# A selective-scan layer and a routed expert layer on one core: a tail written anew, and small norm work and POOL's readouts moved

## The edit

Three things are changed.

**In the batch loop**: the three small instructions leave DVE. ACT negates the means (a 4-column activation in `scales_x` and in `scales_x1`) and makes `keep`; POOL multiplies the two shifts (`shifts_x` at step 30, `shift_x1` at step 16). POOL's `read_state` of step s-1 now stands after the `scan_input` of step s (`BEHIND = 1`). The running counts start at zero in each tile of 128 tokens: the count matmul is four products of 128 columns, `cnt` is one bf16 tile, and ACT's copy of the tiles' ends is gone.

**The last batch after the scan** has code of its own on PE, ACT and DVE, spread over the eight PSUM banks: copies shared by ACT and DVE, gelu, sigmoid and silu read PSUM directly, the norm is split between ACT and DVE, and the routing (top 8, weights, counts) comes before most of the shared expert. The counts of the first 124 tiles are loaded (2 MB) while the last scan ends, those of the last four after the last batch's counts are stored. A bf16 matmul sums the tile counts (`add_counts`); per group of four experts two DVE comparisons (`sets`), eight ACT shifts (`shift_counts`) and eight bf16 matmuls (`pick_rows`) bring each slot's row of counts to PSUM, where DVE finds the tokens (`tokens`). No counts are gathered by POOL.

**The experts** are written out without a loop and worked in pairs. Rows are gathered six ahead, eight buffers each for rows, weights and results. ACT scales with the weight (`weigh`), DVE's work is `fold` and `add_joint`. For a pair, DVE compares the tokens of the even with those of the odd expert (`match`, after PE's `turn_rel`), a matmul (`join`) adds the odd expert's common rows to the even one's, and the odd one's are sent to the pad. So the two scatters of a pair are issued together, and the pair waits once for the pair before. A pair's `down` comes one expert later on PE. The weights of an expert are one DMA of 384 KB in place of two.

The diff, cut to its core:

```diff
-                sp.dma_start(at(counts_v, q), cnt[h][:, :]).then_inc(counts_stored, 16)
-                if isinstance(q, int) and q == B - 1:
-                    sp.wait_ge(counts_ready, B)
-                    sp.dma_start(ends.rearrange("(e t) -> e t", t=TILES), tile_ends[:, :]).then_inc(ends_stored, 16)
+                sp.dma_start(at(counts_v, q), cnt[:, :].rearrange("e (i k) -> e i k", i=NT)).then_inc(counts_stored, 16)
...
-                sp.dma_start(ewd[r], d).then_inc(e_weights[r], 16)
...
-            store_out(B - 1)
-            with sp.Fori(1, E // ER) as it:
-                for r in range(ER):
-                    weights(it * ER + r, r)
+            sp.wait_ge(end_out, 2)
+            sp.dma_start(out_v[B - 1], outb.rearrange("p (i d) -> p i d", i=NT)).then_inc(out_stored, 16)
+            for e in range(ER, E):
+                weights(e, e % ER)
...
+            def shifts_x(k):
+                pool.wait_ge(scales0_ready, 5 * k + 3)
+                pool.tensor_tensor(shift[:, 0:2, :], rstd[:, 0:2, :], mv[:, 0, :, 0].unsqueeze(1).broadcast_to([P, 2, NT]),
+                                   ALU.mult).then_inc(scales0_ready, 1)
+
+            def shift_x1(k):
+                pool.wait_ge(scales2_ready, 4 * k + 3)
+                pool.tensor_tensor(shift[:, 2, :], rstd[:, 2, :], mv[:, 1, :, 0], ALU.mult).then_inc(scales2_ready, 1)
...
+                    if post and s == SHIFT2:
+                        shift_x1(b - 1)
+                    if s == SHIFT0 and not (isinstance(b, int) and b + 2 >= B):
+                        shifts_x(b + 2)
...
-                    if s in ON_POOL:
-                        read_state(b, h, s)
-
+                    if s - BEHIND in ON_POOL:
+                        read_state(b, h, s - BEHIND)
+                    elif post and s < BEHIND and NS + s - BEHIND in ON_POOL:
+                        read_state(b - 1, 1 - h, NS + s - BEHIND)
...
+            def gather(e):
+                pool.wait_ge(in_ready, e // EG + 1)
+                wait(pool, e_res, e // 2 - ER // 2 + 1)
+                pool.indirect_dma_start(out=got[e % ER], out_offset=None, in_=table,
+                                        in_offset=bass.IndirectOffsetOnAxis(ap=row_in[:, e:e + 1], axis=0))\
+                    .then_inc(e_gathered[e % ER], 16)
...
-            for e in range(E - IR, E):
-                expert(e, e % IR)
+            for u in range(E // 2):
+                for e in (2 * u, 2 * u + 1):
+                    if e + AHEAD < E:
+                        gather(e + AHEAD)
+                pool.wait_ge(out_ready, 2 * u // EG + 1)
+                pool.wait_ge(e_res, u + 1)
+                wait(pool, e_scattered, 32 * u)
+                for e in (2 * u, 2 * u + 1):
+                    scatter(e)
             pool.wait_ge(e_scattered, 16 * E)
...
-                act.wait_ge(scales0_ready, 4 * k + 1)
+                act.activation(mv[:, 0, :, 0:1], mv[:, 0, :, 0:1], ACT.Identity, scale=-1.0).then_inc(scales0_ready, 1)
+                act.wait_ge(scales0_ready, 5 * k + 1)
                 act.activation(rstd[:, 0:2, :], rstd[:, 0:2, :], ACT.Exp, scale=-0.5).then_inc(scales0_ready, 1)
+                act.wait_ge(scales0_ready, 5 * k + 3)
+                act.activation(keep[:, :], rstd[:, 0, :], ACT.Identity, bias=1.0).then_inc(scales0_ready, 1)
...
-                act.wait_ge(made, MADE)
-                act.activation(cnt[h][:, :], pobank[0:E, :], ACT.Identity, bias=cnt[1 - h][:, L - 1:L])\
...
-                act.copy(tile_ends[:, bass.ds(q * NT, NT)], cnt[h][:, P - 1:L:P]).then_inc(counts_ready, 1)
+                act.copy(cnt[:, :], pobank[0:E, :]).then_inc(post_read, 1)
...
+                    act.wait_ge(bounds, 3)
+                if i == 0:
+                    wait(act, rows_picked, g - 1)
+                one = tile_counts[:, e * P:e * P + P - 1]
+                act.activation(plus[g % 2][:, i, 0:P - 1], one, ACT.Identity, bias=starts[:, e:e + 1])
+                act.activation(minus[g % 2][:, i, 0:P - 1], one, ACT.Identity, bias=back[:, e:e + 1], scale=-1.0)\
...
+                act.wait_ge(e_o, e + 1)
+                wait(act, e_scattered, 32 * (e // 2 - ER // 2 + 1))
+                act.activation(res_e[e % ER], ps[:, 4 + e % 2, 0:DM], ACT.Identity,
+                               scale=got[e % ER][:, DM + e:DM + e + 1]).then_inc(e_scaled, 1)
+
...
-                    gate(it * ER + r, r)
-                    copy_rows(it * ER + r + 1, r + 1)
-            for e in range(E - ER, E):
-                gate(e, e)
+            for e in range(E + 1):
+                if e < E:
+                    gate(e)
                 if e + 1 < E:
                     copy_rows(e + 1, e + 1)
+                if e > 0:
+                    weigh(e - 1)
+                if e + FOUND * EG < E:
+                    shift_counts(e + FOUND * EG)
 
         @block.tensor
...
+            def pick_rows(g):
+                pe.wait_ge(shifted, EG * g + EG)
+                pe.wait_ge(sets_ready, g + 1)
+                wait(pe, picked_read, g)
+                for i in range(EG):
+                    pe.matmul(ps[:, 6, i * P:(i + 1) * P], from_start[g % 2][:, i, :], plus[g % 2][:, i, :],
+                              start=True, stop=False)
+                    m = pe.matmul(ps[:, 6, i * P:(i + 1) * P], from_stop[g % 2][:, i, :], minus[g % 2][:, i, :],
+                                  start=False, stop=True)
+                m.then_inc(rows_picked, 1)
+
+            def turn_rel(g):
+                pe.wait_ge(rel_ready, g + 1)
+                wait(pe, same_ready, g)
+                for k in range(EG // 2):
+                    e = EG * g + 2 * k
+                    m = pe.transpose(ps[:, 1, k * P:(k + 1) * P], rel[:, e:e + 1].broadcast_to([P, P]), ident[:, :])
+                m.then_inc(rel_turned, 1)
...
             turn_rows(0, 0, 0)
-            experts(0, 0, ER + 1)
-            with pe.Fori(1, E // ER - 1) as it:
-                experts(it * ER, it, ER + 1)
-            experts(E - ER, E // ER - 1, ER)
+            for e in range(E + 3):
+                if e < E:
+                    gate_up(e)
+                if e + 1 < E:
+                    turn_rows(e + 1, 0, 0)
+                if 0 < e <= E:
+                    down(e - 1)
+                if e % 2 == 1 and e >= 3:
+                    join((e - 3) // 2)
+                g = e // EG + FOUND
+                if g < E // EG and e % EG == EG - 1:
+                    pick_rows(g)
+                if e in (0, 2):
+                    turn_rel(e // 2 + 1)
+                if FOUND < g <= E // EG and e % EG == 1:
+                    turn_rel(g - 1)
...
-
-            def shifts_x(k):
-                dve.wait_ge(scales0_ready, 4 * k + 2)
-                dve.scalar_tensor_tensor(shift[:, 0:2, :], mv[:, 0, :, 0].unsqueeze(1).broadcast_to([P, 2, NT]), -1.0,
-                                         rstd[:, 0:2, :], ALU.mult, ALU.mult).then_inc(scales0_ready, 1)
-                dve.tensor_scalar(keep[:, :], rstd[:, 0, :], 1.0, None, ALU.add).then_inc(scales0_ready, 1)
-
-            def shift_x1(k):
-                dve.wait_ge(scales2_ready, 3 * k + 2)
-                dve.scalar_tensor_tensor(shift[:, 2, :], mv[:, 1, :, 0], -1.0, rstd[:, 2, :], ALU.mult, ALU.mult)\
-                    .then_inc(scales2_ready, 1)
...
+            def sets(g):
+                es = slice(EG * g, EG * g + EG)
+                wait(dve, rows_picked, g - 1)
+                across = slots[:, :].unsqueeze(1).broadcast_to([P, EG, P])
+                dve.tensor_tensor(from_start[g % 2], across, starts[:, es].unsqueeze(2).broadcast_to([P, EG, P]),
+                                  ALU.is_ge)
+                dve.tensor_tensor(from_stop[g % 2], across, stops[:, es].unsqueeze(2).broadcast_to([P, EG, P]),
+                                  ALU.is_ge).then_inc(sets_ready, 1)
+
+            def tokens(g):
+                es = slice(EG * g, EG * g + EG)
+                row = ps[:, 6, :].rearrange("p (k m) -> p k m", k=EG)
+                dve.wait_ge(rows_picked, g + 1)
+                dve.tensor_scalar(fits[g % 2][:, :, 0:P - 1], row[:, :, 0:P - 1], slot[:, 0:1], None, ALU.is_le)\
                     .then_inc(find_step, 1)
...
+                dve.wait_ge(find_step, 3 * g + 1)
+                dve.tensor_reduce(before[:, es], fits[g % 2][:, :, 0:P - 1], AX.X, ALU.add).then_inc(find_step, 1)
...
+            def match(g):
+                odd = slice(EG * g + 1, EG * g + EG, 2)
+                dve.wait_ge(rel_turned, g + 1)
+                wait(dve, e_joint, EG // 2 * (g - 3))
+                dve.tensor_tensor(same[g % 4], ps[:, 1, 0:EG // 2 * P].rearrange("p (k m) -> p k m", k=EG // 2),
+                                  rel[:, odd].unsqueeze(2).broadcast_to([P, EG // 2, P]), ALU.is_equal)\
+                    .then_inc(same_ready, 1)
...
```

(28 more changed lines are left out.)

489 lines of the change are left out of this document (298 added, 191 removed).

## The computation

```python
xn = layernorm(layernorm(x)) * ln_g + ln_b
xp, z = split(xn @ in_proj_w.T)                 # 512 + 512 channels
u = silu(conv4(xp) + conv_b)
dt, Bm, Cm = split(u @ x_proj_w.T);  dt = softplus(dt @ dt_proj_w.T + b)
h[t] = exp(dt * A) * h[t-1] + dt * u * Bm       # 16 states per channel
y = (sum_n h * Cm + u * D) * silu(z)
m = gelu(y @ out_proj_w.T) @ glu_w.T + glu_b
x1 = x + layernorm(x) + m[:256] * sigmoid(m[256:])

v = layernorm(x1)
shared = (silu(g) * up) @ sdown_w * sigmoid(v @ shared_gate_w)
w, idx = top_k(softmax(v @ gate_w), 8);  w = w / w.sum()
# an expert takes its first 128 tokens in the order of tokens
routed = sum over a token's experts of w * ((silu(g_e) * up_e) @ down_e)
out = x1 + shared + routed
```

## The kernel as it stood

| | us |
|---|---|
| median of 3 runs | 4608.77 (4603.74 to 4612.37) |
| the profiled execution's own time | 4609.06 |
| its span | 4607.3 |
| batch loop and what comes before it, to the last sum of states | 4173.6 |
| rest of the last batch, routing, to the first expert's multiply | 113.7 |
| 64 experts, to the end of the span | 320.0 |

### One profiled run, no edit

One profiled execution on the slowest core, in us unless ns is written; L12 is line 12 of the kernel. 1 busy time (PEld: TensorE's weight loads), 2 busy tenths in 40 slices (PEclk: granted clock), 3 DMA queues, 4 the chain that ended last, 5 costly groups with the idle time before them and its releaser, 6 DMA issues.

```text
span 4607.3 us, 55489 instructions
## 1 busy us (share of the span) xinstructions
PE 3685.3 (80%) x16000; PEld 2374.8 (52%) x16000; DVE 3889.2 (84%) x4054; ACT 3164.8 (69%) x4931; POOL 4003.9 (87%) x1934
## 2 busy tenths in 40 slices
PE   4688888888888888888888888888888888877455
PEld 2455555555555555555555555555555555553344
DVE  4899889998989989998999899998999899993433
ACT  4677777777777777777877777777777777763111
POOL 3999889998999989998989999899999898991576
PEclk7789888899889989898989988898988898888666
DMA  3222222222222222222222212222222222210665
GB/s 121 88 99 81 70 97 83 73 99 100 95 99 97 68 86 91 66 95 99 99 95 99 90 61 99 83 70 99 99 98 97 100 66 84 91 57 17 174 158 131
DMA packets 147381, 423.29 MB, mean 92 GB/s; under 512 B 15521, under 2 KB 98657, under 8 KB 113777
## 3 DMA queue, kind: packets, MB, share of 16 engines
q1 hardware_dynamic: 123504, 362.73, 21.3%
q0 software_dynamic: 23552, 56.64, 6.5%
HBM read 333.17 MB, written 52.59 MB: 84 GB/s over the span
## 4 chain that ended last, share of the span: by engine, by line
DVE 27%; issue 23%; PE 19%; POOL 18%; ACT 9%; DMA 2%; DVEq 1%; POOLq 0%; ACTq 0%; SPq 0%
POOL hs L381 11%; DVE ps L1173 10%; DVE hs L1173 6%; POOL hs L390 4%; PE ps L871 4%; ACT ps L506 3%; PE ps L810 3%; PE ps L834 3%; PE ps L880 2%; PE ps L854 2%; DVE xc L1075 2%; PE ps L799 2%; ACT L488 1%; DVE stats L1046 1%; PE ps L904 1%
## 5 line engine op out<-in xcount | busy, mean ns | idle before, releaser
L381 POOL TENSOR_TENSOR hs<-dtu,b_all 128x1024 f32<-128x1024 f32 x1024 | 2426.8, 2422 | 0.8
L506 ACT ACTIVATE ps<-dt,neg_a 128x512 f32<-128x512 f32 x2048 | 1326.3, 683 | 506.4 <-DVE hs L1183 288.9
L390 POOL TENSOR_TENSOR hs<-hs,c_all 128x1024 f32<-128x1024 f32 x512 | 1228.4, 2399 | 311.5 <-DVE hs L1173 311.2
L1173 DVE TENSOR_TENSOR_SCAN hs<-ps,hs 128x1024 f32<-128x1024 f32 x512 | 1167.5, 2281 | 190.4 <-ACT ps L506 153.5
L810 PEld LDWEIGHTS ps<-ident,hs 128*128 128x128 f32 x8192 | 1042.8, 153 | 503.0 <-issue 421.7
L810 PE MATMUL ps<-ident,hs 128*128 128x128 f32 x8192 | 1170.7, 294 | 88.2 <-issue 46.7
L1173 DVE TENSOR_TENSOR_SCAN ps<-ps,hs 128x1024 f32<-128x1024 f32 x512 | 1169.5, 2284 | 64.4 <-ACT ps L506 61.6
L1183 DVE TENSOR_TENSOR hs<-ps,c_all 128x1024 f32<-128x1024 f32 x512 | 626.2, 1223 | 28.9
L919 PE MATMUL ps<-mT,w_sgu 128*128 128x512 f32 x1024 | 508.5, 620 | 86.7 <-ACT hid L660 43.1
L834 PE MATMUL ps<-xnT,w_in 128*128 128x512 f32 x512 | 273.1, 660 | 88.4 <-DVE xc L1075 86.1
L1075 DVE SCALAR_TENSOR_TENSOR xc<-ps,cw_sb,xc 128x509 f32<-128x509 f32 (+2 forms) x384 | 285.5, 743 | 34.3 <-ACT xc L559 25.2
(11 more groups left out here) (121 smaller groups left out, 4507.4 us busy)
## 6 DMA issues: line engine op xcount, KB each, us to landing
b_all<-bc SPq DMA_DIRECT2D x128, 1024.0 KB, 6.1
c_all<-bc SPq DMA_DIRECT2D x128, 1024.0 KB, 7.6
dt<-dtu POOLq DMA_DIRECT2D x64, 512.0 KB, 5.6
table<-rows SPq DMA_DIRECT2D x32, 640.0 KB, 3.8
xin<-x SPq DMA_DIRECT2D x32, 512.0 KB, 3.6
out<-mT SPq DMA_DIRECT2D x32, 512.0 KB, 3.8
c_all<-egu_w SPq DMA_DIRECT2D x64, 256.0 KB, 2.8
c_all<-edown_w SPq DMA_DIRECT2D x64, 128.0 KB, 2.9
```

The lines of the kernel that those rows point to most:

```text
L381: pool.tensor_tensor(ring(h, hf, n), dtu[:, JH * hf:JH * hf + JH, :], b_all[:, n, :].unsqueeze(1).broadcast_to([P, JH, L]), ALU.mult)\
L390: pool.tensor_tensor(ring(h, hf, n), ring(h, hf, n), c_all[:, n, :].unsqueeze(1).broadcast_to([P, JH, L]), ALU.mult)\
L506: i = act.activation(state_of(n)[:, k, :], dt[:, j, :], ACT.Exp, scale=neg_a[:, j, n:n + 1])
L1173: dve.tensor_tensor_scan(inputs if s in ON_POOL else whole, whole, inputs, 0.0, ALU.mult, ALU.add).then_inc(state_ready, 1)
```

## Timing with the edit

New time over old: 0.9569, so faster.

| | before | after |
|---|---|---|
| median | 4610.57 us (4603.74 to 4625.88, 4 runs) | 4414.74 us (4398.31 to 4427.95, 4 runs) |
| ratio, 95% interval | | 0.9569 (0.9526 to 0.9613) |
| span of the profiled execution | 4607.3 | 4426.0 |
| to the last gate of y (L1084, now L1240) | 4173.6 | 4099.4 |
| from there to the first expert's multiply (L1014, now L1089) | 113.7 | 73.5 |

The forecast was 4384 us and 4290 to 4470; the measured gain is 196 us by the medians. The profiled execution of the changed kernel is the slowest of its four runs, 13 us over their median. Lines in the changed kernel: POOL's input L388, its readout L397, its products L418 and L423; DVE's scan L1327 (its readout L1337), gate of y L1240, last instruction of a turn L1290; scatter L472; SP's rows L298, its spread of B and C L290 and L294.

A forecast was written before the change was run, and what follows sets the result against it. DVE's pace was taken to set the batch loop and POOL's queue the expert loop. Span 4607.3 - 108 (loop) - 41 (tail) - 76 (experts) = 4382, plus 1.8 outside the span: 4384 us, range 4290 to 4470.

The forecast's parts named there:

- The loop, 108: Batch loop: small instructions leaving DVE save 3.5 us a batch, times 31 batches, 108 us.
- the forecast's even count for the later readout: Batch loop: POOL's later read fills waits but may delay PE by up to 2.4 us; both sides counted even, 0.
- They stand between scans, where DVE has no hole: all 3.91 us come off its queue: Batch loop: removing DVE's three small instructions shortens its queue by their full 3.91 us a batch.
- The tail, 113.7 to 73: Last batch, gate of y to first expert's multiply: 113.7 us falls to 73, 41 us earlier; logits at 35.
- hidden behind PE: Last batch: counts' store and load through DRAM, 2 x 2 to 4 us, covered by PE's work.
- The experts, 244: Expert part: 320.0 us falls to 244, 76 less: 14 to fill, 31 pairs at 7.2, then 1.9 + 5.0.
- with DMA traffic closer together 7.2: Expert pairs: the 6.95 us chain of scatter landings stretches to 7.2 under denser DMA traffic.
- PE did not set the experts: Rival, experts: PE at 1.2 GHz sets pairs at 8.4 us, 38 us more, 4422; chance 0.13.
- Scatters did not land in turn: Rival, experts: two scatters in flight land one after the other, 2 x 4.8 us a pair, 4464; chance 0.05.
- POOL's later reads did not hold PE: Rival, batch loop: in-order PE waits for POOL's later reads, 13.3 us a batch lost, 4904; chance 0.04.
- Nothing in the loop: Rival, batch loop: POOL's queue holds PE once DVE is quicker, so no gain, 4492; chance 0.12.
- 6.5 a batch: Rival, batch loop: POOL's readouts stop waiting for DVE, gaining 6.5 us a batch, 93 less, 4291; chance 0.15.

The follow-up runs named there:

- e2: Changed kernel with the three small instructions back on DVE, POOL's and ACT's small ones removed, readouts still late: 4490.22 us, ratio 0.9764.
- e1: Changed kernel with POOL's readouts back at their old, earlier place (BEHIND = 0): 4410.73 us, ratio 0.9575.
- e3: Changed kernel with both loop changes undone (shorter count kept), new tail and experts alone: 4500.35 us, ratio 0.9778.
- e4: Changed kernel with the third norm's shift made by ACT in four one-column activations, POOL's product L423 gone: 4415.03 us, ratio 0.9575.
- e12: Changed kernel with SP issuing the spread of B and C before waiting for the rows, plus e7's order in the tail: 4372.22 us, ratio 0.9496.
- e5: Changed kernel with all five small norm operations on POOL, none on ACT: 4389.86 us, ratio 0.9516.
- e11: Changed kernel with three more small 4-column ACT activations per batch, results unused: 4384.44 us, ratio 0.9510.
- e7: Changed kernel with SP issuing three experts' weights instead of eight before the last counts' store, five after the late load: 4401.55 us, ratio 0.9545.
- e9: Changed kernel with five small norm operations and the routing-weight products on POOL, plus e7's order: 4382.07 us, ratio 0.9497.
- e8: Changed kernel without the weights' loads from expert 8 on, so output is not the layer's: 4386.22 us, ratio 0.9496.

## Afterwards

### Why the prediction was right, and where it was off

The sum was 4384 against 4414.74, a gain of 225 against 196; by the two spans it is 181.3 = 74.2 in the loop + 40.2 in the tail + 66.9 in the experts, against 108 + 41 + 76.

**The loop, 108.** The mechanism was right: e2 shows that the three DVE instructions make the gain, and the forecast's even count for the later readout holds within the noise, some 10 us (e1, and e2 beside e3). The size was off: 74 in the profiled pair, 87 by medians (e3 to e1 and e4), 2.8 us a batch and not 3.5. The step that was off is that "They stand between scans, where DVE has no hole: all 3.91 us come off its queue". Off the queue they came: over the twelve iterations between the jumps DVE's time outside holes fell from 234.5 to 227.8 us for two batches, 3.3 a batch (neighbouring instructions overlap by a little, so it is less than the sum of their durations). But DVE has holes, and they grew, from 22.9 to 24.7 us for two batches. Most of that is the hole at the jump back, from 2.99 to 4.23 us in the mean, 13 times 1.24 = 16 us in all. Yet a long hole alone doesn't give the slow pace: e1 has it just as long, its other holes are shorter (21.8 in all), and two batches take 249.6, 3.9 us a batch gained. What separates e1's profile from the changed kernel's is that DVE waits less for decays near step 20, and the cause of that stays open. In e12, always at the faster pace, it is (257.4 - 249.2) / 2 = 4.1 us a batch: 3.3 from the instructions and 0.8 from shorter holes, which the forecast had at nothing. The 0.4 taken off for ACT is unproved: e5 and e11 show no price in either direction. And the 128.0 a batch from which the forecast started is the window's length by 16; by the gates it was 128.7 in the middle of the loop.

What the page Perfetto Trace Analysis of the Trainium skill (section "Optimizing Scalar/DVE Operations") says, that moving work between VectorE and GpSimd might not help, and by which the loop's term would be 0, is not what this case measured: 77 to 90 us. What was moved was long only when it met one of POOL's products (0.16 us otherwise); on POOL, in order with those products, a shift takes 0.2 us, and keep 0.23 in e5.

**The tail, 113.7 to 73.** It came to 73.5, but by two errors that cancel. To the logits 25.8 us, where I said 35: 18.5 us gained, not 9. And the counts' way through DRAM was not "hidden behind PE": that step took 2 to 4 us for the store from a quiet row, when the change puts 3 MB of weights ahead of it in SP's queue. It took 14.6, and PE waited 9.15. With e7's order the tail is 63.1 (e7 and e12; 66.0 in e9, whose logits start 1.9 us later).

**The experts, 244.** 253.1: filling the pipe 10.2 where I had 14; 31 pairs at 7.54 where I had 7.2 (10.5 us more); 9.1 from the last pair to the end where I had 6.9. The step off in size is "with DMA traffic closer together 7.2": 0.25 us over the quiet 6.95 for traffic, and it costs at least 0.7 (e8: 6.82 without weights). The lock of DVE's comparisons on POOL's scatters, up to 10 us, was 3 of 64 scatters at 2.0 in place of 1.6 us: 1.3 us. Two of them lay beside both comparisons of a group (0.68 us each) and one beside the second, but another scatter with 1.19 us of them beside it took 1.58, so what held the three isn't shown. By the page SBUF — State Buffer of the Trainium skill (section "Who interferes with whom"), by which such a comparison doesn't starve POOL, it would be 0; the trace is near that, not at it: in e8 nine scatters took 1.8 to 2.1 us, each beside both comparisons.

**The rivals.** PE did not set the experts: its granted clock was 0.84 from 4200 to 4250, where the kernel before had 0.68 in its expert loop, and pairs are 7.54 apart in the mean, not 8.4. Scatters did not land in turn: in the last pairs, where nothing else moves, starts are 6.5 us apart, not 2 x 4.8. POOL's later reads did not hold PE (e1). "Nothing in the loop" and "6.5 a batch" are both excluded by e2 and e3. The signs listed beforehand: batches of 126.3 in the middle of the loop (252.6 / 2), not 124.5; pairs at 7.54, inside "not over 8". That the tail met its number is luck; the loop and the experts were both forecast too fast.
